# Second layer norm of a graph network: the inverse root on VectorE from the bits of the number, in place of ScalarE's square root

## What was changed

For each of the seven groups, ScalarE's square root of the reciprocal is taken out. VectorE forms an estimate of the inverse root by a shift and an integer subtraction on the bits, and improves it in four Newton steps of three operations. Every one of these 14 operations is linked to the one before.

```diff
@@ ScalarE, node_stage
                 for g in group_at(s):
-                    act.wait_ge(var_ready, g + 1)
-                    nc.scalar.activation(rstd[:, group_tiles(g)], nmr[:, group_tiles(g)], ACT.Sqrt).then_inc(std_ready, 1)
                     act.wait_ge(norm_ready, g + 1)
@@ VectorE, node_stage
                     link(v.tensor_scalar(var[:, at], mv[:, at, 1], EPS, None, ALU.add))
-                    v.reciprocal(nmr[:, at], var[:, at]).then_inc(var_ready, 1)
-                    dve.wait_ge(std_ready, g + 1)
+                    root = rstd[:, at].bitcast(I32)
+                    link(v.tensor_scalar(root, var[:, at].bitcast(I32), 1, None, ALU.logical_shift_right))
+                    link(v.tensor_scalar(root, root, -1.0, float(0x5F3759DF), ALU.mult, ALU.add))
+                    for _ in range(4):
+                        link(v.tensor_tensor(nmr[:, at], rstd[:, at], rstd[:, at], ALU.mult))
+                        link(v.scalar_tensor_tensor(out=nmr[:, at], in0=nmr[:, at], scalar=-0.5, in1=var[:, at], op0=ALU.mult, op1=ALU.mult))
+                        link(v.scalar_tensor_tensor(out=rstd[:, at], in0=nmr[:, at], scalar=1.5, in1=rstd[:, at], op0=ALU.add, op1=ALU.mult))
                     v.scalar_tensor_tensor(out=nmr[:, at], in0=mv[:, at, 0], scalar=-1.0, in1=rstd[:, at],
                                            op0=ALU.mult, op1=ALU.mult).then_inc(norm_ready, 1)
```

## The program it belongs to

```python
def _layernorm(x, axis=-1, eps=1e-05):
    m = jnp.mean(x, axis=axis, keepdims=True)
    v = jnp.var(x, axis=axis, keepdims=True)
    return (x - m) / jnp.sqrt(v + eps)

h = jnp.maximum(_layernorm(x), 0.0)
# first layer: gate = sigmoid(silu(rbf @ W1 + b1) @ W2 + b2); aggr = segment_sum(gate * h[src], dst)
upd = jax.nn.silu(jnp.concatenate([h, aggr], axis=-1) @ U1 + c1) @ U2 + c2
x = x + h + upd
h = jnp.maximum(_layernorm(x), 0.0)             # the second layer norm
y = jax.nn.silu(h @ W_in.T + b_in)
# second layer: six steps term = segment_sum(term[src], dst) * inv_deg / i, summed
x = x + diffused(y) @ W_out.T + b_out
```

## Where the time went without the edit

| what | value |
|---|---|
| time, median of 3 runs | 1767.99 us (1765.41 to 1768.5) |
| the profiled execution | 1766.92 us, its span 1765.2 us |
| busy over the span | TensorE 95%, VectorE 53%, ScalarE 49%, GpSimd 33% |
| granted TensorE clock, mean of the span | 0.977 of full speed |
| 700 to 800 us of the span, in the node stage: TensorE busy | 90.06 of 100 us |
| the same stretch: VectorE, ScalarE, GpSimd busy | 51.73, 49.89, 43.51 us |

### Its profile

The page is one execution under the profiler, slowest core; times in us unless marked ns, Lnnn a source line. Parts: engine busy times, 40 slices in busy tenths (PEclk is TensorE's granted clock), DMA queues, the critical chain, the costliest instruction groups (busy, mean ns, idle before and its releaser), DMA issues.

```text
span 1765.2 us, 28474 instructions
## 1 busy us (share of the span) xinstructions
PE 1674.5 (95%) x8713; PEld 1050.3 (60%) x8713; DVE 929.4 (53%) x1853; ACT 867.8 (49%) x1707; POOL 575.0 (33%) x524
## 2 busy tenths in 40 slices
PE   2899999999999997896999979999999999999997
PEld 1677777777777776774666644444444444444554
DVE  6688888888888887455666662222222222222111
ACT  3677777887777784455666632222222222221111
POOL 2677777777777773532000030000000000000000
PEclk7899999999999998997999999999999999999999
DMA  7444444444444440101000000000000000000101
GB/s 189 115 116 118 116 119 117 118 118 117 117 116 117 116 140 12 27 24 47 1 1 1 1 1 0 1 1 1 1 0 1 1 0 1 0 1 1 29 15 31
DMA packets 74221, 90.41 MB, mean 51 GB/s; under 512 B 16480, under 2 KB 59810, under 8 KB 74128
## 3 DMA queue, kind: packets, MB, share of 16 engines
q0 software_dynamic: 22304, 58.80, 11.8%
q1 hardware_dynamic: 50965, 29.60, 6.8%
q10 hardware_dynamic: 868, 0.95, 0.2%
HBM read 79.68 MB, written 10.03 MB: 51 GB/s over the span
## 4 chain that ended last, share of the span: by engine, by line
PE 51%; DVE 1%; ACT 0%; issue 0%; POOL 0%; POOLq 0%
PE ps_term L1203 46%; PE ps_count L1213 4%; PE ps_count L1256 1%; DVE low_sum L1341 1%; PE ps_count L1245 0%; ACT counts L1272 0%; POOL cols_rep L1180 0%; DVE val L1335 0%; ACT low_sum L1281 0%; DVE term L1383 0%; DVE acc L1346 0%; ACT term L1290 0%; DVE hot_part L1327 0%; ACT term L1286 0%; DVE hot_key L1327 0%
## 5 line engine op out<-in xcount | busy, mean ns | idle before, releaser
L1203 PE MATMUL ps_term<-term,counts 125*128 125x512 f16 x3750 | 886.9, 383 | 10.7 <-ACT term L1290 10.7
L1203 PEld LDWEIGHTS ps_term<-term,counts 125*128 125x128 fp8e4 x3750 | 368.2, 98 | 454.6 <-ACT term L1290 11.2
L641 POOL DMA_INDIRECT hg<-h_nodes,src_of x440 | 481.3, 1094 | 152.9 <-issue 133.7
L666 PE MATMUL psG<-w,hid 128*128 128x256 f32 x1760 | 427.1, 386 | 0.0
L666 PEld LDWEIGHTS psG<-w,hid 128*128 128x128 f32 x1760 | 317.0, 190 | 71.6 <-ACT psG L703 33.1
L1335 DVE SCALAR_TENSOR_TENSOR val<-ps_term,inv_deg,low_sum 125x256 f32<-125x256 f32 x150 | 72.6, 484 | 519.6 <-ACT low_sum L1281 519.6
L1281 ACT ACTIVATE low_sum<-ps_term,inv_deg 125x256 f32<-125x256 f32 x150 | 70.8, 472 | 407.3 <-PE ps_term L1203 407.3
L748 DVE TENSOR_TENSOR sums<-sums,psA 125x257 f32 x440 | 184.6, 420 | 47.2 <-DVE sums L748 46.5
L1213 PE MATMUL ps_count<-hot_key,hot_part 128*128 128x125 f16 x625 | 168.6, 277 | 8.2 <-DVE hot_key L1327 6.9
L715 ACT ACTIVATE msg_hi<-msg 128x1024 f16<-128x1024 f32 x110 | 116.6, 1060 | 92.9 <-DVE msg L775 92.9
L775 DVE SCALAR_TENSOR_TENSOR msg<-gate,hg 128x1024 f32<-128x1024 f32 x110 | 134.8, 1225 | 44.4 <-ACT gate L729 41.0
(11 more groups left out here) (208 smaller groups left out, 1171.8 us busy)
## 6 DMA issues: line engine op xcount, KB each, us to landing
rT<-in_edge_attr_columns SPq DMA_DIRECT2D x440, 32.0 KB
hg<-h_nodes,src_of POOLq DMA_INDIRECT x440
x<-in_x SPq DMA_DIRECT2D x5, 560.0 KB
h_nodes<-h SPq DMA_DIRECT2D x5, 560.0 KB
y_nodes<-acc SPq DMA_DIRECT2D x12, 224.0 KB
out<-term SPq DMA_DIRECT2D x4, 560.0 KB
u<-in_L_gnn_U SPq DMA_DIRECT2D x1, 512.0 KB
out<-term SPq DMA_DIRECT2D x1, 448.0 KB
```

The costliest lines, as they stand in the source:

```text
L641: pool.indirect_dma_start(out=hg[:, n % DEEP, j % NW, :], out_offset=None, in_=h_dram[:, :], in_offset=bass.IndirectOffsetOnAxis(ap=t.src_ ...
L666: last = nc.tensor.matmul(psG[:, j, :], hid[:, g.slot, j % 2, m, j // 2 * WIN:(j // 2 + 1) * WIN], w2[:, m, :], start=False, stop=(j % 2 = ...
L1203: return nc.tensor.matmul(ps[b % SL][:, 0:2 * D], pe_at, term[n][:, k, :], start=(k == 0), stop=(k == NT - 1))
```

## On the chip

Slower: a run takes 1.2% more time than it did.

The changed kernel takes 1785.29 us, the median of 4 runs (1784.47 to 1786.76), against 1766.70 us for the kernel before (4 runs): a ratio of 1.0123, 95% interval 1.0071 to 1.0176, or 18.6 us more. Some executions of several of these kernels, the one before included, come out about 12 us shorter than the rest (1752.8 us is one), and that makes the intervals wide.

A forecast was written before the change was run, and what follows sets the result against it. TensorE was taken to bound the node stage, held up mostly by the layer norm. Seven groups at 2.3 us are 16 us, less 2 us for loads, plus 3 us guessed: 17 us slower, 1785 us, likely between 1778 and 1791.

The forecast's parts named there:

- The length of the chain: In each group's norm, 14 linked operations at 0.20 us take 2.8 us in place of 0.45 us, 2.3 us more.
- Later by the same amount for TensorE: In the node stage, a later norm makes TensorE later nearly one for one: seven groups at 2.3 us, 16 us.
- The table loads give back one or two of 1.28 us: Near the node stage's end, where TensorE waits for the sigmoid-weighted unit, one or two ScalarE loads come back, 2 us.
- Three us for GpSimd and the clock: A guess of 3 us added for VectorE operations held up by GpSimd and a lower TensorE clock after longer waits.
- The strongest way to the other side: ScalarE's queue, freed of loads, brings the sigmoid-weighted unit and copies earlier, winning back the chain's cost: 1766 us; faster 0.04.

## Afterwards

### Why the prediction was right, and which of its terms were not

The prediction was 1785 us, 17 us slower; the kernel took 1785.29 us, 18.6 us slower than before. The side, the cause and the total were right. That the total came out within a microsecond is luck, since two terms were mis-sized and made up for each other.

**The main cause, said outright.** The inverse root by 14 linked VectorE operations takes 2.77 us where the way by ScalarE's square root and back took 0.45 us, and it stands on the path to the ReLU that TensorE already waited for. TensorE's waits for that ReLU went from 8.3 to 21.1 us in the six groups, and the longer waits let its clock fall to the lower level for the work behind them. When the same chain was put earlier in VectorE's order, ahead of an add on which it does not depend, the kernel took 1766.31 us, the time of before (ratio 0.9997, interval 0.9969 to 1.0026): the chain costs by its place on the path. TensorE's slower work is the other part: 8.0 us of the loss, against 10.7 us of longer idle time. With two Newton steps in place of four the kernel took 1773.88 us, and the waits fell to 14.0 us, each of the six by the 1.18 us that the chain was shorter.

**The length of the chain (0.20 us an operation, 2.3 us more a group): right.** The trace has 2.77 us for 14 operations, 0.198 us each, and a difference of 2.32 us.

**"Later by the same amount for TensorE", seven groups, 16 us: too large.** The waits grew by 12.8 us. Five groups grew by 2.3 us each. The seventh, of one tile, shows no wait for the ReLU: at the end of the stage other work stands ahead of its turn. Group 1 grew by only 1.2 us, because there the kernel before had lost time that the new one did not: the small VectorE operation that adds epsilon to the variance had lasted 0.91 us beside a GpSimd add, and after the change it lasted 0.17 us. The other 0.4 us are the add of the down product, which had started 0.48 us after TensorE's product and now started 0.11 us after it.

**The table loads give back one or two of 1.28 us, 2 us: right for the waits, too small for the time.** TensorE's wait for the sigmoid-weighted unit at the end of the stage fell from 4.2 to 2.2 us. With the loads put back by an unused root the kernel took 1790.26 us, 5 us more than the changed one: 2.2 us of wait, and the rest slower matmuls behind the longer waits, at a granted clock of 0.50 in place of 0.77. The other loads were hidden, as the prediction had it: up to the turn of the sixth group the two kernels took the same 133 us. Before the change ScalarE did the seven loads for the root while it waited for the variance, and the seven back behind the ReLU or later. The Trainium skill ("ScalarE: Activation LUTs", section "What ACT_TABLE_LOAD costs") states about 1283 ns for the load itself; the traces agree with 1.28 us, but in this kernel 14 loads, 18.0 us of ScalarE's time, were worth only 5 us.

**Three us for GpSimd and the clock: the term that failed most.** In the changed kernel the chain met no GpSimd add and lost nothing to it: none of its operations lasted over 0.18 us. One operation on the inverse degrees did last 2.19 us beside such adds, but VectorE then stood idle for 2.94 us, so it cost nothing. The clock alone cost 8 us: TensorE's busy time for the same 576 instructions of the stage rose from 115.9 to 123.9 us. That this goes by the waits was shown by matmuls on old data in them: the chain was as long as before, the up product behind the turn took 3.55 us again in place of 4.73, and the kernel took 1777.45 us, 7.8 us less than the changed one. TensorE's own work then took 113.6 us, less even than the 115.9 us of the kernel before. So of the 18.6 us some 8 are clock and some 11 are wait less what the loads gave back. The prediction's 16 less 2 plus 3 was in truth 12.8 less 2.0 plus 8.0, which is 18.8.

**The strongest way to the other side, that the freed ScalarE wins it back: it did not happen.** ScalarE's work was freed of about 20 us, but TensorE waited for VectorE's chain.

**VectorE's time as such.** It would be too simple to say that the chain is free off the path. With the old root kept and the same 14 operations done uselessly behind the step's last copy, the kernel took 1776.39 us: in two steps, which also hold the inverse degrees and the patch keys, VectorE had no slack, and the copy that TensorE needs came later (its waits for it went from 2.6 to 7.5 us). In the first of the two GpSimd's adds took part, beside which one of VectorE's operations lasted 2.20 us in place of 0.18. By that trace 3.8 us of the loss are TensorE's idle time and 6.0 us its slower work; no run was made to separate them.

### What to carry to other kernels

Ask of an operation not which engine has time for it, but what waits for its result: a short hop to another engine and back (0.45 us here) beats 14 dependent operations of 0.2 us each, however small, and table loads that fall into a wait cost little (nothing up to the sixth of the seven groups here). A wait of TensorE costs more than its own length if the clock falls in it, so add the slower work behind it to the sum (8.0 us here, on 10.7 us of idle time). Before the root is made cheaper, look whether it can stand earlier: with the old root, moving the norm ahead of an add on which it does not depend gave 1760.64 us, a ratio of 0.9972 to before.

### What the runs showed of the hardware that had not been expected

- **Small VectorE operations can stall for a GpSimd operation's length.** With the chain moved earlier, operations on four elements a row lasted 1.1 to 1.2 us in place of 0.16 while GpSimd ran adds of 1.26 us back to back, and the chain took 9.65 us. The Trainium skill ("SBUF — State Buffer", section "Who interferes with whom") says that VectorE operations with two inputs in SBUF, or in a two-port mode, and GpSimd operations that read SBUF exclude each other for a whole instruction; the trace agrees, and it shows how a long chain of tiny operations suffers, since one after another can lose most of an add: seven of the 14 did.
- **The clock fell after waits of a few microseconds and not after each.** In the changed kernel the turns behind waits of 5.53, 2.92 and 3.33 us ran at the lower level at once (1.10 us for four), while those behind 2.48 and 2.93 us took 0.65 us; after the first of these two the clock was at the lower level soon after (the up product took 5.23 us), after the second it was not (3.55 us). Behind 3.92 us the turn took 0.90 us. The length of the wait alone does not sort them: in the kernel before, a turn took 0.65 us behind a wait of 3.20 us and 1.10 us behind one of 1.61 us. The Trainium skill ("TensorE: Matmul & The Clock Gate", section "What's actually happening") has it that "the default state is throttled, and activity releases the throttle"; the run with matmuls in the waits agrees, with a granted clock of 0.98 in the stage against 0.90.
